# Scattering scaled expert results to token order beside the next block, with a second projection bank in layer 0

## The chip, the cores and the metric

One core of one Trainium2 chip runs the kernel. Its engines are TensorE (PE in the profile: matrix products, with its weight loads as PEld), VectorE (DVE), ScalarE (ACT), GpSimd (POOL, which also issues indirect DMAs, that is gathers and scatters by a list of rows) and SyncE (SP, which issues all other DMAs). The metric is the time of one execution on the device in microseconds; lower is better.

## The reference

Four sequences of 512 tokens with 256 features go through two layers. Each adds a layer-normalised branch to x.

```
x = x + layernorm(attention_A(layernorm(x)))          # 16 heads of 128, causal, rotary, biases
x = x + layernorm(block_B(layernorm(x)))

block_B(x):  h = x + attention(rmsnorm(x), ...)       # 32 heads of 64, causal
             return h + moe(rmsnorm(h), ...)

moe(t):      probs = softmax(t @ gate_w);  topw, topi = top_k(probs, 2)
             topw = topw / sum(topw)
             up = t @ w1[e];  gated = relu(up) * (t @ w3[e]);  down = gated @ w2[e]      # F = 1024, 8 experts
             out = sum over the two chosen experts e of topw[e] * down[e]
```

## The kernel before

**Attention.** Layer 0 and layer 1 are 16 steps each. A step is a pair of a sequence and a group of heads; layer 0 has 16 score units per step (256 units in all), layer 1 has 32. For a unit, TensorE writes scores to one of four score banks (`score_bank[unit % N_SCORE]`), VectorE masks them and takes the maximum, ScalarE takes the exponential, TensorE turns the probabilities and multiplies them by the values. Beside the units run the projections of the next step (`project`, L817 to L819, taken by ScalarE at L1094) and the output product of the last one (`output`, L905 to L907, added by VectorE into `acc` at L1542). Both use one and the same PSUM bank (`x_banks`, one bank), so each waits until the one before has been taken. What runs beside which unit is written in tables of (what, step, unit): `OWN`, `ROUTE`, `BEGIN`, and, for the last sequence, `ROUTE_LATE`, whose numbers are block and slot of the expert stage. Each engine walks through these tables in the same order.

**Routing.** For each sequence b the tokens' rows are normalised (`rtok`), turned, multiplied by the gate weights and ranked; each token gets two slots (`slot_of[0]`, `slot_of[1]`), one in the list of each of its two experts, and POOL writes the rows of `rtok` to `slot_rows` in memory with 8 indirect DMAs per sequence (`scatter`). The lists are padded to blocks of 256 slots: 23 blocks. A table (`table_early`, `table_late`) tells which expert and which rows each block has. The shares of the two experts are kept in `share`.

**Expert blocks.** Each of the 23 blocks has 8 slots of work, f = 0 to 7. In each, TensorE multiplies the block's tokens by a part of w1 and w3 (L998 to L1000: high by high, low by high, high by low half of the fp32 values) and the gated rows of an earlier slot by w2 (L1012 to L1016). ScalarE makes high halves, VectorE and POOL make low halves: POOL `w13_lo` (L729, 128x512, three per block) and `w2_lo` (L785, 128x256, eight per block). VectorE takes the result of block j-1 in slot 3 of block j (`take_result`, a copy of 128x512 out of PSUM, L1627) and the turned tokens of block j+1 in slot 6 (`take_block`, `slot_lo`, L1504). Tokens, results and weights have two buffers each, by the parity of the block. SyncE loads for block j the weights (L538 twice 1 MB, L542 1 MB), then the tokens of the block (`slot_tok`, L550, 256 KB), and stores the result of block j-2 (L555, 256 KB) over the block's own rows in `slot_rows`. The memory of `slot_tok` lies in a region that attention uses until its end, so the first load of tokens waits for attention's last output product to be turned (`o_psum_ready`). Blocks 0 to 3 are written out, since the last sequence is still being routed beside them; most others run in loops.

**The end.** Once all results are stored, POOL gathers for each of the 16 token tiles the row of each of its two slots (32 indirect DMAs, L801) into `rows_all` and `second_rows` (the latter in the space of `w_even`). For each of the four sequences VectorE adds both, scaled by `share` (L1680), to `acc`, takes moments (L1283, L1292), normalises (L1670) and adds to x (L1673), which SyncE stores (L598). The final normalisation of a sequence is issued after the moments of the next.

## Time and profile before

| what | us |
|---|---|
| median of 3 runs | 2008.36 (2005.55 to 2010.58) |
| the profiled execution | 2006.41 |
| its span, from the first to the last instruction | 2004.7 |
| of it layer 0 (35 to 657 us) | 622 |
| layer 1 (657 to 1497) | 840 |
| passage to the experts, blocks 0 to 3 (1497 to 1605) | 108 |
| blocks 4 to 22 (1605 to 1944) | 339 |
| end (1944 to 2004.7) | 60.7 |

In the whole span TensorE is busy for 1828.3 us (91%), VectorE 1572.5 (78%), ScalarE 1314.4 (66%), POOL 832.5 (42%). The mean granted TensorE clock is 0.974 of full speed. Times in the rows below are microseconds from the span's start; L numbers are lines of the kernel. A number in brackets behind a row is the time its engine stood idle ahead of it, with the engine and instruction that ended the idle time. SPq is SyncE's queue.

### The profile page before, as it was taken

The numbers are of one execution on the slowest core, as the hardware profiler recorded it, in microseconds if no ns is written. First come the engines' busy times: TensorE is split into PE (matmuls) and PEld (weight loads), VectorE is DVE, ScalarE is ACT, GpSimd is POOL, SyncE is SP. The second block draws the span as 40 slices with busy tenths as digits, with TensorE's granted clock in tenths as the row PEclk, the third lists the DMA queues.
The fourth block names the chain that finished last, engine by engine and source line by source line (L and its number), as shares of the span: only waits on it lengthen the run. The fifth ranks groups of instructions, "written<-read, shape, count | busy, mean of one in ns | idle before, by whom it ended". The sixth has DMA issues, their size and how long they took to land.

```text
span 2004.7 us, 37625 instructions
## 1 busy us (share of the span) xinstructions
PE 1828.3 (91%) x11636; PEld 1381.1 (69%) x11636; DVE 1572.5 (78%) x4278; ACT 1314.4 (66%) x3744; POOL 832.5 (42%) x1004
## 2 busy tenths in 40 slices
PE   5999999999999999999999999999988799999970
PEld 3677777777767666566656565666558799999970
DVE  6988988997896788788878878887866677777756
ACT  3666656656666777778677867777765477777750
POOL 5534534543553342224132323222305555555545
PEclk9999999999999999999999999999999899999995
DMA  3111311221110000000010001000114456655523
GB/s 103 66 59 59 115 59 58 88 87 59 54 53 27 27 27 28 27 28 27 28 48 27 27 27 48 28 27 11 53 74 146 161 198 214 220 212 203 190 85 112
DMA packets 88030, 160.05 MB, mean 80 GB/s; under 512 B 5184, under 2 KB 60992, under 8 KB 87872
## 3 DMA queue, kind: packets, MB, share of 16 engines
q1 hardware_dynamic: 84800, 149.72, 21.7%
q0 software_dynamic: 3072, 8.39, 1.3%
q8 instruction: 78, 1.28, 0.3%
q14 instruction: 80, 0.66, 0.1%
HBM read 127.16 MB, written 30.93 MB: 79 GB/s over the span
## 4 chain that ended last, share of the span: by engine, by line
PE 60%; DVE 22%; ACT 8%; issue 6%; POOL 2%; DMA 1%; ACTq 0%; POOLq 0%; SPq 0%; DVEq 0%
PE bank L890 7%; PE bank L875 6%; PE bank L867 5%; PE bank L998 4%; PE bank L1000 4%; PE bank L999 4%; PE bank L885 4%; DVE negmax L1350 4%; DVE probs L1526 4%; PE bank L905 3%; PE bank L906 3%; PE bank L907 3%; DVE oT_lo L1531 3%; DVE times_sin L1321 2%; PE bank L851 2%
## 5 line engine op out<-in xcount | busy, mean ns | idle before, releaser
L1117 ACT ACTIVATE probs<-bank,negmax 128x128 f32<-128x128 f32 (+3 forms) x768 | 410.8, 535 | 281.7 <-DVE negmax L1350 276.7
L1128 ACT ACTIVATE probsT<-bank 128x128 f32<-128x128 f32 (+3 forms) x768 | 339.5, 442 | 129.5 <-PE bank L875 125.7
L1350 DVE TENSOR_REDUCE negmax<-bank 128x1 f32<-128x128 f32 (+3 forms) x768 | 372.8, 486 | 19.1 <-PE bank L852 18.9
L875 PE MATMUL bank<-identity,probs 128*128 128x128 f32 x1920 | 337.2, 283 | 39.9 <-ACT probsT L1128 33.9
L875 PEld LDWEIGHTS bank<-identity,probs 128*128 128x128 f32 x1920 | 213.5, 142 | 217.0 <-issue 105.9
L1526 DVE TENSOR_SCALAR probs<-probs,rinv 128x128 f32<-128x128 f32 (+3 forms) x768 | 360.6, 470 | 0.1
L665 POOL TENSOR_TENSOR w_lo<-w_qkv,w_hi 128x256 fp32r<-128x256 f32 x192 | 162.5, 846 | 413.6 <-ACT w_hi L1056 410.1
L998 PE MATMUL bank<-slot_hi,w_hi 128*128 128x256 f32 x736 | 211.1, 287 | 17.5 <-POOL w_lo L729 12.1
L1341 DVE TENSOR_TENSOR bank<-bank,causal 128x128 f32<-128x128 f32 x512 | 149.8, 293 | 94.0 <-PE bank L867 92.4
L679 POOL TENSOR_TENSOR times_cos<-projected,cosT 128x512 f32<-128x512 f32 x80 | 118.2, 1478 | 227.6 <-ACT projected L1094 225.8
L999 PE MATMUL bank<-slot_lo,w_hi 128*128 128x256 f32 x736 | 210.1, 285 | 0.0
L1000 PE MATMUL bank<-slot_hi,w_lo 128*128 128x256 f32 x736 | 210.0, 285 | 0.0
L867 PE MATMUL bank<-k_both,qT 64*128 64x128 f32 (+3 forms) x1024 | 208.5, 484 | 1.3 <-ACT probs L1117 1.3
L851 PE MATMUL bank<-kT,qT 128*128 128x128 f32 (+3 forms) x512 | 180.4, 435 | 0.0
L817 PE MATMUL bank<-hT_hi,w_hi 128*128 128x512 f32 x384 | 171.4, 446 | 8.6 <-ACT projected L1094 4.5
L1636 DVE TENSOR_TENSOR gated<-bank,rectified 128x256 f32<-128x256 f32 x184 | 77.3, 420 | 118.5 <-ACT rectified L1242 117.7
L1242 ACT ACTIVATE rectified<-bank 128x256 f32<-128x256 f32 x184 | 70.7, 384 | 141.5 <-PE bank L1000 141.4
L905 PE MATMUL bank<-wo_hi,oT_hi 128*128 128x256 f32 x512 | 150.6, 294 | 9.7 <-ACT projected L1094 5.3
L1117 ACT ACTIVATION_READ_ACCUMULATOR probs<-bank,negmax 128x1 f32 x768 | 158.7, 207 | 0.0
L890 PE MATMUL bank<-probsT,v 128*64 128x512 f32 (+3 forms) x1024 | 158.0, 452 | 0.7 <-ACT probsT L1128 0.7
L998 PEld LDWEIGHTS bank<-slot_hi,w_hi 128*128 128x128 f32 x736 | 143.1, 194 | 18.4 <-issue 14.4
L819 PE MATMUL bank<-hT_hi,w_lo 128*128 128x512 f32 x384 | 155.0, 404 | 0.0
(195 smaller groups left out, 4509.3 us busy)
## 6 DMA issues: line engine op xcount, KB each, us to landing
w_even<-w_in_dram SPq DMA_DIRECT2D x36, 1024.0 KB, 7.1
w_odd<-w_in_dram SPq DMA_DIRECT2D x33, 1024.0 KB, 7.0
slot_rows<-router_T SPq DMA_DIRECT2D x35, 512.0 KB, 5.5
w_qkv<-wa_in_dram SPq DMA_DIRECT2D x16, 768.0 KB, 4.4
w_qkv<-wb_in_dram SPq DMA_DIRECT2D x16, 768.0 KB, 4.4
w_o<-oa_in_dram SPq DMA_DIRECT2D x16, 512.0 KB, 4.2
w_o<-ob_in_dram SPq DMA_DIRECT2D x16, 512.0 KB, 5.4
slot_tok<-slot_rows SPq DMA_DIRECT2D x23, 256.0 KB, 8.3
```

The lines of the kernel that those rows point to most:

```text
L851: pe.matmul(dst[:, 0:w], qT[:, h, q * P:w], kT[:, step % 2, 0:w], start=True, stop=False)
L867: pe.matmul(score_bank[(unit + i) % N_SCORE][:, 0:w], qT[rows, j, q * P:w], k_both[rows, step % 2, j // 2, 0:w], start=True, stop=True).th ...
L875: mm = pe.transpose(turn_bank[unit % N_TURN][:, k * P:(k + 1) * P], probs[:, unit % N_PROB, k * P:(k + 1) * P], identity[:, :])
L890: mm = pe.matmul(o_bank[i * D2:(i + 1) * D2, k * P:S], v[:, step % 2, k, kv * D2:(kv + 1) * D2], probsT[:, j % 2, i, k, k * P:S], start=(k ...
L905: pe.matmul(half, oT_hi[:, j, rows], wo_hi[:, j, :], start=(j == 0), stop=False)
L998: pe.matmul(half, w13_hi[:, n, k, cols], slot_hi[:, par, k, :], start=(k == 0), stop=False)
L999: pe.matmul(half, w13_hi[:, n, k, cols], slot_lo[:, par, k, :], start=False, stop=False)
L1000: mm = pe.matmul(half, w13_lo[:, n, k, cols], slot_hi[:, par, k, :], start=False, stop=(k == KT - 1))
L1117: act.activation(probs[:, i, 0:w], score_bank[unit % N_SCORE][:, 0:w], ACT.Exp, bias=negmax[:, i:i + 1], accum_out=rowsum[:, i:i + 1]).the ...
L1128: act.activation(probsT[:, j % 2, i, 0:q + 1, q * P:(q + 1) * P], turn_bank[unit % N_TURN][:, 0:(q + 1) * P].rearrange("p (k n) -> p k n", ...
L1350: dve.tensor_reduce(negmax[:, i:i + 1], score_bank[unit % N_SCORE][:, 0:(query_tile(unit) + 1) * P], AX_X, ALU.max, negate=True).then_inc( ...
L1526: dve.tensor_scalar(probs[:, i, 0:w], probs[:, i, 0:w], rinv[:, i:i + 1], None, ALU.mult)\
```

## The change

1. Results. `take_result` no longer copies: it multiplies each half of the block's result by the share of each slot (`block_share`), two TENSOR_SCALAR. `send_result` on POOL then scatters the two halves with two indirect DMAs to `token_rows` in memory, which has a row for each (choice, token) and spare rows for empty slots. Row numbers and shares travel beside the tokens: `marks` (row number and share of each token and choice) is scattered to `slot_marks` by a second indirect DMA beside each scatter of rows, SyncE loads `block_marks` behind each `slot_tok`, and `take_block` makes `result_row` and `block_share` of it by two operations of 128x2. Since these are overwritten there, `take_block` of block j+1 first waits until both sends of block j-1 have landed (`result_stored`). POOL sends after the last `w2_lo` of a block, which itself now waits for the result of the block before. SyncE stores no results.
2. The end. Eight direct loads of 512 KB from `token_rows` take the place of the 32 gathers, and each sequence has two plain sums of 128x1024 in place of eight scaled ones of 128x256.
3. `slot_tok` has memory of its own; the wait for `o_psum_ready` before its first load is gone.
4. Layer 0 has three score banks and two banks for projection and output, layer 1 four and one as before. At the layer's boundary two waits are added.
5. Scatters of the first three sequences move from a step's second half to the next step; the last sequence's routing moves one to two slots earlier, and its scatters are spread over all 8 slots of block 2. In block 0 the first `w13_lo` of POOL moves in front of the `w2_lo`.
6. Once, in setup: POOL makes the row numbers (two iotas, a memset, two casts), SyncE clears `slot_marks`.

The diff, cut to its core:

```diff
-N_SCORE = 4
-N_X = 1
+N_SCORE = (3, 4)
+N_X = (2, 1)
...
-         ("ranks", 2, 10), *spread("route_slots", 2, (12, 13, 15)),
-         *spread("scatter", 2, (18, 21, 22, 24, 26, 27, 29, 30)))
+         ("ranks", 2, 12), *spread("route_slots", 2, (13, 14, 15)),
+         *spread("scatter", 3, (2, 3, 4, 5, 6, 13, 14, 16)))
...
-ROUTE_LATE = (*spread("route_rows", 0, (1, 1, 2, 2)), ("route_turn", 0, 4, 0), ("route_turn", 0, 5, 1),
-              ("logits", 0, 7), ("route_logits", 1, 0), ("route_exp", 1, 1), *spread("route_top", 1, (2, 3, 4, 5)),
-              ("ranks", 1, 6), *spread("route_slots", 1, (7, 8, 9)), *spread("scatter", 2, (1, 1, 2, 2, 3, 3, 4, 4)),
-              *spread("table_late", 2, (2, 3, 4, 5)))
+ROUTE_LATE = (*spread("route_rows", 0, (1, 1, 2, 2)), ("route_turn", 0, 3, 0), ("route_turn", 0, 4, 1),
+              ("logits", 0, 5), ("route_logits", 0, 6), ("route_exp", 0, 7), *spread("route_top", 1, (0, 1, 2, 3)),
...
+X_INDEX = [n % N_X[0] for n in range(len(FIRST_TILES))]
+for slot in sorted(EVENTS):
+    for event in EVENTS[slot]:
+        if event in X_NUMBER:
+            X_INDEX.append(X_NUMBER[event] % N_X[int(slot >= start_of(FIRST))])
...
+def x_before(number):
+
+    return max(n for n in range(number) if X_INDEX[n] == X_INDEX[number])
+
+
+def score_index(unit):
+    return unit % N_SCORE[layer(place_of(unit)[0])]
...
-        score_bank, x_banks, turn_bank, o_bank = bank[0:4], (bank[7],), bank[4:6], bank[6]
+        score_bank, x_banks, turn_bank, o_bank = bank[0:4], (bank[7], bank[3]), bank[4:6], bank[6]
...
+        token_rows = nc.dram_tensor("token_rows", (TOPK * T + SLOT_ROWS, H), F32).ap()
...
+            def clear_marks():
+                sp.wait_ge(marks_ready, 2)
+                sp.dma_start(slot_marks.rearrange("(p r) m -> p r m", p=P), empty[:, :, :]).then_inc(rows_cleared, 16)
...
-            def store_result(j, rows, par):
-                sp.wait_ge(result_ready, RESULT0 + j + 1)
-                sp.dma_start(slot_rows[rows, :].rearrange("(a p) h -> p a h", p=P),
-                             result[:, par, :, :]).then_inc(result_stored[par], 16)
+                sp.dma_start(block_marks[:, par, :, :], slot_marks[rows, :].rearrange("(a p) m -> p a m", p=P))\
+                    .then_inc(block_loaded[par], 16)
...
-                sp.wait_ge(scattered[b], 16 * TOPK * QT)
-            sp.wait_ge(o_psum_ready, OPSUM0 + QTILES * STEPS)
+                sp.wait_ge(scattered[b], 32 * TOPK * QT)
...
+                sp.wait_ge(block_T_ready, j - 1)
                 load_block(rows, par)
-                store_result(j - 2, rows_before, par)
...
+            for par in range(2):
+                sp.wait_ge(result_stored[par], 16 * SA * ((BLOCKS + 1 - par) // 2))
+            for b in range(B):
+                for n, dst in enumerate((rows_all[:, :, :], second_rows)):
+                    at = n * T + b * S
+                    sp.dma_start(dst[:, tiles_of(b), :], token_rows[at:at + S, :].rearrange("(i p) h -> p i h", p=P))\
+                        .then_inc(gathered[b], 16)
...
+                pool.indirect_dma_start(out=slot_marks, out_offset=bass.IndirectOffsetOnAxis(
+                    ap=slot_of[n][:, i:i + 1], axis=0), in_=marks[:, i, n, :], in_offset=None)\
+                    .then_inc(scattered[b], 16)
+                sent[b] += 2
...
+            def send_result(j, par):
+
+                for a in range(SA):
+                    pool.indirect_dma_start(out=token_rows, out_offset=bass.IndirectOffsetOnAxis(
+                        ap=result_row[:, par, a:a + 1], axis=0), in_=result[:, par, a, :], in_offset=None)\
+                        .then_inc(result_stored[par], 16)
+
             def split_expert(j, par, beside=False):
                 for f in range(FT):
-                    if f in POOL_LOW and not (isinstance(j, int) and j == 0 and f < SPLIT_LAG):
+                    if f in POOL_LOW:
                         split_low(j, par, f)
-                    pool.wait_ge(w2_high_ready, FT * j + f + 1)
-                    pool.tensor_tensor(w2_lo[:, f, :], w2[par][:, f, :], w2_hi[:, f, :].bitcast(F32), ALU.subtract)\
-                        .then_inc(w2_ready, 1)
+                    if f == FT - 1:
+                        pool.wait_ge(result_ready, RESULT0 + j)
+                    split_down(j, par, f)
                     if beside:
                         route(LAST_SLOT + FT * j + f)
-
-            for j in range(PEELED + 1):
+                send_result(j - 1, 1 - par)
+
+            split_low(0, 0, POOL_LOW[1])
+            for f in range(FT):
+                if f == SPLIT_LAG:
+                    split_low(0, 0, POOL_LOW[2])
+                split_down(0, 0, f)
...
-            for i in range(TILES):
-                for n, dst in enumerate((rows_all[:, :, :], second_rows)):
-                    pool.indirect_dma_start(out=dst[:, i, :], out_offset=None, in_=slot_rows,
-                                            in_offset=bass.IndirectOffsetOnAxis(ap=slot_of[n][:, i:i + 1], axis=0))\
-                        .then_inc(gathered[i // QT], 16)
+            pool.wait_ge(result_ready, RESULT0 + BLOCKS)
+            send_result(BLOCKS - 1, 0)
...
+                pe.wait_ge(probs_ready, PROBS0 + unit + 1 - N_SCORE[0])
...
+                if unit == start_of(FIRST):
+                    pe.wait_ge(probs_ready, PROBS0 + unit)
+                elif unit == start_of(FIRST) + 2:
+                    pe.wait_ge(*emptied(max(n for n in range(X_ALL) if X_INDEX[n] == 1)))
+                pe.wait_ge(probs_ready, PROBS0 + unit + 2 - N_SCORE[1])
...
+            def take_block(j, par, sent_before):
                 dve.wait_ge(block_high_ready, j + 1)
+                if not (isinstance(sent_before, int) and sent_before == 0):
+                    dve.wait_ge(result_stored[par], 16 * SA * sent_before)
+                dve.tensor_copy(result_row[:, par, :], block_marks[:, par, :, 0])
+                dve.tensor_copy(block_share[:, par, :], block_marks[:, par, :, 1])
...
-                dve.tensor_copy(result[:, par, :, :], down_bank[par][:, :].rearrange("p (a h) -> p a h", a=SA))\
-                    .then_inc(result_ready, 1)
+                if not (isinstance(stored_before, int) and stored_before == 0):
+                    dve.wait_ge(result_stored[par], 16 * SA * stored_before)
+                for a in range(SA):
+                    ins = dve.tensor_scalar(result[:, par, a, :], down_bank[par][:, a * H:(a + 1) * H],
+                                            block_share[:, par, a:a + 1], None, ALU.mult)
+                ins.then_inc(result_ready, 1)
...
-                dve.wait_ge(gathered[b], 16 * TOPK * QT)
-                for n, rows in enumerate((rows_all[:, :, :], second_rows)):
-                    for i in batch(b):
-                        ins = dve.scalar_tensor_tensor(out=acc[:, i, :], in0=rows[:, i, :], scalar=share[n][:, i:i + 1],
-                                                       in1=acc[:, i, :], op0=ALU.mult, op1=ALU.add)
-                    link(ins)
+                dve.wait_ge(gathered[b], 16 * TOPK)
+                for rows in (rows_all[:, :, :], second_rows):
+                    at = tiles_of(b)
+                    link(dve.tensor_tensor(acc[:, at, :], acc[:, at, :], rows[:, at, :], ALU.add))
```

POOL in blocks 0 and 1 of the expert stage, before. `w_lo` is any low half of weights, of the even or odd buffer; L729 is w13, L785 is w2.

```order
L624 TENSOR_TENSOR inv_r<-inv_r,newton 128x4
L785 TENSOR_TENSOR w_lo<-w_even,w_hi 128x256 x4
L729 TENSOR_TENSOR w_lo<-w_even,w_hi 128x4x128
L785 TENSOR_TENSOR w_lo<-w_even,w_hi 128x256 x2
L729 TENSOR_TENSOR w_lo<-w_even,w_hi 128x4x128
L785 TENSOR_TENSOR w_lo<-w_even,w_hi 128x256 x2
L785 TENSOR_TENSOR w_lo<-w_odd,w_hi 128x256
L729 TENSOR_TENSOR w_lo<-w_odd,w_hi 128x4x128
L785 TENSOR_TENSOR w_lo<-w_odd,w_hi 128x256 x3
```

The same place afterwards (L767 is w13, L827 is w2):

```order
L659 TENSOR_TENSOR inv_r<-inv_r,newton 128x4
L767 TENSOR_TENSOR w_lo<-w_even,w_hi 128x4x128
L827 TENSOR_TENSOR w_lo<-w_even,w_hi 128x256 x4
L767 TENSOR_TENSOR w_lo<-w_even,w_hi 128x4x128
L827 TENSOR_TENSOR w_lo<-w_even,w_hi 128x256 x4
L827 TENSOR_TENSOR w_lo<-w_odd,w_hi 128x256
L767 TENSOR_TENSOR w_lo<-w_odd,w_hi 128x4x128
L827 TENSOR_TENSOR w_lo<-w_odd,w_hi 128x256 x3
```

The w13 half now stands ahead of the first four w2 halves. And POOL in block 2 before, from the block's first row (`w_even`):

```order
L785 TENSOR_TENSOR w_lo<-w_even,w_hi 128x256
L729 TENSOR_TENSOR w_lo<-w_even,w_hi 128x4x128
L785 TENSOR_TENSOR w_lo<-w_even,w_hi 128x256
L711 DMA slot_rows<-rtok,slot_of 18176x256 x2
L785 TENSOR_TENSOR w_lo<-w_even,w_hi 128x256
L711 DMA slot_rows<-rtok,slot_of 18176x256 x2
L785 TENSOR_TENSOR w_lo<-w_even,w_hi 128x256
L711 DMA slot_rows<-rtok,slot_of 18176x256 x2
L729 TENSOR_TENSOR w_lo<-w_even,w_hi 128x4x128
L785 TENSOR_TENSOR w_lo<-w_even,w_hi 128x256
L711 DMA slot_rows<-rtok,slot_of 18176x256 x2
```

And afterwards, from the row ahead of the same one. `result,result_row` is the send of block 0's result, which ends block 1 (that of block 1's ends block 2 in the same way), `marks` the new scatter beside each one of rows:

```order
L833 DMA token_rows<-result,result_row 22272x256 x2
L827 TENSOR_TENSOR w_lo<-w_even,w_hi 128x256
L746 DMA slot_rows<-rtok,slot_of 18176x256
L749 DMA slot_marks<-marks,slot_of 18176x2
L767 TENSOR_TENSOR w_lo<-w_even,w_hi 128x4x128
L827 TENSOR_TENSOR w_lo<-w_even,w_hi 128x256
L746 DMA slot_rows<-rtok,slot_of 18176x256
L749 DMA slot_marks<-marks,slot_of 18176x2
L827 TENSOR_TENSOR w_lo<-w_even,w_hi 128x256
L746 DMA slot_rows<-rtok,slot_of 18176x256
L749 DMA slot_marks<-marks,slot_of 18176x2
```

A pair of sends per block and 8 more scatters have come in, and the scatters begin in the block's first slot. SyncE at the end, before, from the last block's tokens on:

```order
L550 ISA
L550 DMA slot_tok<-slot_rows 128x2x256
...
L555 DMA slot_rows<-result 128x2x256
L598 DMA result_dram<-x 128x4x256 x4
```

and afterwards (rows_all and w_even are the two places for a sequence's rows):

```order
L584 ISA
L584 DMA slot_tok<-slot_rows 128x2x256
L586 ISA
L586 DMA block_marks<-slot_marks 128x2x2
L628 DMA rows_all<-token_rows 128x4x256
L628 DMA w_even<-token_rows 128x4x256
...
L633 DMA result_dram<-x 128x4x256 x4
```

The stores of results are gone and eight loads stand between the last block's tokens and the final stores. VectorE in one `take_block`, with what stands around it, afterwards:

```order
L1685 TENSOR_TENSOR gated_lo<-gated,gated_hi 128x256
L1567 CAST result_row<-block_marks 128x2
L1568 COPY block_share<-block_marks 128x2
L1570 SCALAR_TENSOR_TENSOR slot_lo<-bank,ln_w,slot_hi 128x256 x2
L1577 REGISTER_ALU
L1578 TENSOR_TENSOR w_lo<-w_odd,w_hi 128x4x128
```

The CAST and the COPY are new; the other rows stood in this order before.

## Rows read from the trace of the kernel before

**Rows 1.** Windows: stretch, its length, then busy us by engine.

```profile
35.00:657.00 622.00, 598.55 (x3278) 445.95 (x3277) 534.18 (x1151) 386.74 (x1067) 295.56 (x327) 1.00 0.19 64
...
1497.00:1605.00 108.00, 86.31 (x653) 84.99 (x654) 67.29 (x167) 56.97 (x150) 55.88 (x62) 0.91 0.44 152
1605.00:1944.00 339.00, 338.56 (x2828) 338.26 (x2826) 244.43 (x457) 241.45 (x641) 190.83 (x205) 1.00 0.55 191
1944.00:2004.70 60.70, 0.00 (x0) 0.00 (x0) 32.89 (x97) 0.82 (x4) 31.86 (x32) 0.53 0.36 108
```

**Rows 2.** Chain of waits, the end: start us, us, what.

```profile
1943.60 0.70 DVE result L1627
...
1946.86 1.00 POOL rows_all L801
...
1987.08 2.85 DMA w_even<-slot_rows,slot_of
```

**Rows 3.** Timeline, VectorE, the end: start us, us, instruction, [idle before].

```profile
1958.53 1.67 DVE L1680 SCALAR_TENSOR_TENSOR acc<-rows_all,share,acc 128x256 f32<-128x256 f32 x4 [14.24 <-DMA w_even<-slot_rows,slot_of]
...
1963.80 0.17 DVE L1606 TENSOR_SCALAR square<-mv 128x4 f32<-128x4 f32 x1
...
1989.95 1.67 DVE L1680 SCALAR_TENSOR_TENSOR acc<-rows_all,share,acc 128x256 f32<-128x256 f32 x4 [0.69 <-DMA w_even<-slot_rows,slot_of]
...
1997.12 1.23 DVE L1673 TENSOR_TENSOR x<-x,acc 128x1024 f32<-128x1024 f32 x1
1998.26 0.17 DVE L1666 RECIPROCAL inv<-root 128x4 f32<-128x4 f32 x1
```

**Rows 4.** DMA issues: out<-in, queue, count, KB each, median us to landing.

```profile
slot_tok<-slot_rows SPq DMA_DIRECT2D x23, 256.0 KB, 8.3
...
slot_rows<-rtok,slot_of POOLq DMA_INDIRECT x32, 2.4
```

**Rows 5.** Landing of line 538, 1 MB twice, in block 20.

```profile
DMA to landing us min/median/max: 4.8/5.9/6.9
```

**Rows 6.** Waits (total us, times, longest) and timeline, passage to the experts.

```profile
PE bank L998 <- POOL w_lo L729: 12.1, 2, 8.8
...
PE bank L940 <- DMA slot_tok<-slot_rows: 3.4, 1, 3.4
...
1561.28 1.10 POOL L711 DMA_INDIRECT slot_rows<-rtok,slot_of  x1 [9.09 <-DVE slot_of L1417]
...
1579.76 1.29 POOL L729 TENSOR_TENSOR w_lo<-w_odd,w_hi 128x512 fp32r<-128x512 f32 x1
...
1589.42 0.28 PE L998 MATMUL bank<-slot_hi,w_hi 128*128 128x256 f32 x1
```

**Rows 7.** Waits of TensorE, 0 to 35 us, then layer 0.

```profile
PE bank L817 <- ACT projected L1094: 2.3, 3, 0.8
...
PE bank L905 <- ACT projected L1094: 5.3, 7, 0.9
...
PE bank L817 <- DVE acc L1542: 2.3, 11, 0.2
```

**Rows 8.** Timeline, block 20, VectorE, SyncE and TensorE.

```profile
1898.21 0.68 DVE L1627 COPY result<-bank 128x512 f32<-128x512 f32 x1
...
1901.11 0.89 SPq L538 DMA_DIRECT2D w_even<-w_in_dram  x2
...
1904.88 0.88 DVE L1504 SCALAR_TENSOR_TENSOR slot_lo<-bank,ln_w,slot_hi 128x256 fp32r<-128x256 f32 x2 [0.19 <-ACT slot_hi L1165]
...
1906.10 0.28 PE L998 MATMUL bank<-slot_hi,w_hi 128*128 128x256 f32 x1
```

**Rows 9.** Timeline, the end: POOL, SyncE, VectorE.

```profile
1976.38 1.60 POOL L801 DMA_INDIRECT w_even<-slot_rows,slot_of  x1 [0.30 <-issue]
...
1977.19 24.52 SPq L598 DMA_DIRECT2D result_dram<-x  x4
...
1980.86 1.67 DVE L1680 SCALAR_TENSOR_TENSOR acc<-rows_all,share,acc 128x256 f32<-128x256 f32 x4 [3.71 <-DMA w_even<-slot_rows,slot_of]
```

97 lines of the change are left out of this document (55 added, 42 removed).

## The prediction, made before the changed kernel ran

> **What bounds the kernel now.** I read the kernel first as stages [rows 1]. In layer 0 TensorE works 598.55 of 622 us, in expert blocks 4 to 22 it works 338.56 of 339: there it alone sets the time, and what the change takes from other engines is worth nothing. The passage from attention to experts, 1497 to 1605 us, leaves TensorE idle 21.7 of 108 us. The end, 1944 to 2004.7 us, has no matrix work at all. So three stages can gain, and the block stage can only lose.
>
> **The end (removed: 32 gathers; added: 2 scatters, 8 loads, cheaper sums).** Before, the last result is copied at 1943.60, its store lands, and POOL issues 32 indirect gathers from 1946.86 to 1987.08, one each 40.22 / 31 = 1.30 us; the last lands 2.85 us later [rows 2]. VectorE could take more: its four batches each begin as their gathers arrive, with the last at 1989.95 and then the final normalisation and store [rows 3]. The chain is thus POOL's issue rate.
>
> Afterwards: the copy becomes two scaled moves of 128x256, about 0.42 us each from rows of like size, so the result is ready at about 1944.4. POOL's sends start at 1944.45 and 1945.75 (one cadence of 1.30), and land 2.4 us after the second, the median of a scatter to memory [rows 4]: 1948.15. Then SyncE loads 8 times 512 KB, two for a batch. For the first pair, 1 MB with more queued behind it, I take the least landing of a 1 MB load beside others, 4.8 us [rows 5]; the other end is 6.9 of the same row. First pair: 1952.95. Batch 0 took 1958.53 to 1963.80 + 0.17 = 5.44 us with two groups of four scaled sums, 1.67 each and 0.04 between; now each is one sum of 128x1024, 1.23 us by the residual sum of that shape [rows 3]: 3.41 becomes 2.49, so 5.44 becomes 4.52. A later batch with its neighbour's final part took 1998.26 - 1989.95 = 8.31, now 7.39. After 1998.26 come the last final part and the store, 2004.7 - 1998.26 = 6.44. Sum: 1952.95 + 4.52 + 3 x 7.39 + 6.44 = 1986.1, against 2004.7: **-18.6** (with 6.9 for the first pair -16.5; with loads that land in 4.1 and 7.0 per batch, -20.5). Loads are not the next bound: a pair comes each 2 to 4 us, VectorE needs 7.39. VectorE is now late next.
>
> **The passage to the experts (moved: routing events, scatters, POOL's splits; removed: a wait; added: 8 more indirect DMAs and sends).** Four stalls stand there [rows 6]. (a) TensorE waits 3.4 us for slot_tok, since SyncE held its load back until the attention output was turned, because slot_tok shared memory with attention. It no longer does. Between 0 and 3.4 comes back; what is late next is the low half of attention's output, a single VectorE operation that is nearly done, so I take 2.7. (b) TensorE waits twice, 12.1 us in all, for POOL's low half of w13: about 3.3 in block 0 slot 4, 8.8 in block 2. The first goes with the new order (the w13 half in front of the four w2 halves) and half a us of it may stay; with (a) everything from block 1 on is some 6.3 us earlier. (c) In block 2 POOL stands idle 9.09 us for slot_of and starts its scatters at 1561.28. Routing is two slots earlier (2 x 2.2 us, a block of 339 / 19 = 17.8 us by 8) and 6.3 us shifted: slots come at about 1550.6. But now POOL has more: from 1561.28 to the end of block 3's first w13 half, 1579.76 + 1.29 = 1581.05, were 19.8 us with 8 scatters; with 16 DMAs and the two sends of block 1 that is ten more, 10 x 1.30 = 13.0, and about 2.2 for two splits that formerly lay ahead: 35.0, to 1585.6. That half is wanted by block 3's slot 1, 1589.42 before. So TensorE is held to 1589.42 - 1585.6 = 3.8 us of gain, not to the 15 that three vanished stalls would suggest: **-4** (if the 8-byte DMAs issue in half the time -8; if they take twice as long, TensorE's wait moves but the gain is gone, and -1 stays from the start). The late table (excess about 2.4 in block 3's start) hides behind the same wait.
>
> **Layer 0 (a score bank becomes a second projection bank).** At the start three projections wait for ScalarE to empty the only bank, 2.3 us. Later TensorE waits 2.3 us in 11 places for the output sum (L1542) and 5.3 in 7 places at L905 for the projection [rows 7]; outputs also need oT_lo, which comes only a little before the bank, so I count 2.3 + 2.3 + about 2, **-6.6**. Against it: scores of unit n now wait for the exponential of n-3, not n-4. With about 622 / 256 = 2.43 us per unit the third one back is over 1 us early in all but a few units; I take +0.6, up to +4. Net **-6** (range -9 to -2).
>
> **Small work added.** Setup on POOL (two counts, two casts, a memset) lies beside attention where POOL is idle half the time: 0 to 1, taken 0.5. In attention B the 24 extra mark DMAs and the moved scatters of batches 0 to 2 sit on POOL with over ten units until their readers: 0, bounds -2 and +2. In each expert block VectorE gets a cast and a copy of 128x2 before slot_lo. slot_lo began at 1904.88, ran 0.88 for its two halves, and TensorE began the next block at 1906.10 [rows 8]: slack 0.34 us. Two tiny operations of 0.1 to 0.2 us use it up: 0 to 0.2 per block, some 19 blocks: **+2**. The two scaled moves cost 0.16 us more than the copy, in front of an idle stretch: nothing. POOL's two sends per block, 2 x 1.30, meet a POOL that works 190.83 of 339 us [rows 1]; 18 x 2.6 = 47 more still leaves it 100 us idle: nothing, but a w13 half stands behind the wait for result_ready if the result is late. The mark loads are two small transfers behind slot_tok, whose 8.3 us landing [rows 4] ends some 6 us before it is turned: nothing.
>
> **The new wait, on which all depends.** take_block(j+1), VectorE, slot 6 of block j, now waits until both sends of block j-1 have landed, because it overwrites their row numbers. Behind it on VectorE stand slot_lo of the next block and then the low half for slot 0; TensorE waits for slot_lo with 0.35 us of slack. In block 20 the result is ready at 1898.21 + 0.84 = 1899.05; the last w2 half of POOL (0.8) comes first, the sends issue at about 1899.9 and 1901.2, and would land 2.4 later, 1903.6, in front of 1904.88: 1.3 us of slack. But SyncE issues 3 MB of weights from 1901.11 [rows 8], into the same time. A row shows what then happens at least once: the gather issued at 1976.38, just ahead of a 512 KB store at 1977.19, was used only at 1980.86, 4.48 us later [rows 9], where the last one took 2.85 [rows 2]. That is 1.6 us more, beside a transfer of 2.9. In my forecast the sends slip in between the packets of the loads and lose less than 1.3 us: cost 0.
> The Trainium skill (DMA: Bandwidth & Descriptors, Queues, rings and completion order) says that each DMA engine takes turns between its queue rows and drains a whole packet before it switches. By that rule a send waits for packets, not for a load, and the sum would stay as it is. The row of 4.48 us speaks against the rule here, since one store put that gather off by more than half of the store's own length; going by the row is rival B, 19 us more.
>
> **Sum.** -18.6 - 4 - 6 + 0.5 + 2 = -26.1: span 1978.6; the profiled execution was 2006.41 with a span of 2004.7, 1.7 around it: 1980.3. The median of the three runs, 2008.36, lies 2 us over the profiled one; I go half way: **1981** (own range 1972 to 1989).
>
> **Rivals.**
> B: the sends pass only once the first 1 MB load is through. It lands 4.8 us after 1901.11 [rows 5], at 1905.9; take_block then starts 1905.95 and not 1904.88, and with 0.35 less slack and 0.3 of small work TensorE waits 1.0 us per block, 19 blocks: +19, **2000**. For: the 4.48 us gather. Against: the send is issued at the same moment as the load, not after it.
> C, the other side: the sends wait for two loads, or for all, as the gather waited for the end of its store. Two end at about 1901.5 + 6.9 = 1908.4: 3.5 us per block, 19 blocks, +66, **2047**; all, with slot_tok at 1903.91 + 8.3 = 1912.2, give +7.3 per block, **2119**. It turns slower from 1.4 us per block on (27 of gain over 19 blocks). For: a 512 KB store held a whole gather. Against: here the requests are many and not one, and the DMA engines are busy 0.55 of that stage [rows 1].
> D: the loads and the DMAs do fine, but three score banks make TensorE wait (up to +4), and the passage gives nothing as POOL's chain of 18 DMAs replaces the wait: **1990**.
>
> **Chances.** A 0.38, B 0.30, C 0.21, D 0.11. Under 0.3% (6 us) nothing can be told from no change, so faster means below 2002.3: A, D nearly whole, and two thirds of B, 0.67. Same: most of the rest of B and bits of D and C, 0.10. Slower: C and the upper edge of B, 0.23. The range takes in A, B and D and leaves C out: 1968 (end -20.5, bank -9, passage -8, no small work) to 2012 (B at 1.6 us per block).
>
> **What would show it.** The last batch's sums should start 28.7 us after the last result is taken, and the span should end 42.5 us after it (1943.60 to 2004.7, 61.1, before). Gaps at L940 and block 0's slot 4 gone, one POOL wait left in blocks 2 or 3. In blocks 4 to 22 a block takes 339 / 19 = 17.8 us [rows 1] and stays so if A holds; under B it is 18.8 and the new wait appears on VectorE with a DMA as releaser, under C over 21. Layer 0 near 616 us, with waits on L1542 and L1094 gone from projections. I am wrong if the period grows, if the first pair of loads takes over 7 us, or if score matmuls begin to wait for exponentials.

## The result and the profile afterwards

The changed kernel takes 2103.55 us (median of four, 2095.22 to 2108.45) against 2008.11 us: ratio 1.0471, 95% interval 1.0435 to 1.0507, slower. The forecast was 1981 with a range to 2012; the time lies between the two prices of rival C (2047 and 2119), which had a chance of 0.21.

The profiled execution took 2108.45 us, span 2106.6. These are starts of TensorE's work, read from both timelines (us from the span's start):

| | before | after | change of the stretch ahead |
|---|---|---|---|
| first scores of layer 0 | 34.8 | 32.1 | -2.7 |
| first scores of layer 1 | 657.5 | 648.2 | -6.6 |
| last scores of layer 1 | 1485.7 | 1479.9 | +3.5 |
| block 5, first up product | 1622.7 | 1639.0 | +22.1 |
| last product of block 22 | 1943.3 | 2062.5 | +102.9 |
| end of the span | 2004.7 | 2106.6 | -17.3 |

Two of the three gains came, in layer 0 and at the end, and the expert blocks took 125 us back, in the passage and after it. A block lasted 17.71 us and now lasts 23.89 (blocks 5 to 21). The same in the windows of the kernel afterwards (columns as in [rows 1]; the passage no longer ends at 1605, so the third and fourth stretch split otherwise than before):

```profile
35.00:657.00 622.00, 602.39 (x3314) 448.95 (x3313) 525.50 (x1170) 389.87 (x1080) 302.21 (x334) 1.00 0.19 64
...
1497.00:1605.00 108.00, 77.95 (x563) 76.36 (x562) 60.38 (x161) 49.07 (x132) 62.83 (x69) 0.84 0.40 130
1605.00:2065.00 460.00, 393.17 (x2881) 389.50 (x2880) 239.39 (x524) 245.79 (x653) 237.82 (x251) 0.87 0.42 145
2065.00:2106.60 41.60, 0.00 (x0) 0.00 (x0) 28.82 (x72) 0.82 (x4) 0.96 (x1) 0.54 0.47 158
```

In the block stage TensorE is busy 393.17 of 460 us, where it was 338.56 of 339. Two things stand there: 67 us without work, and nearly the same products (2881 records against 2828; this window also holds the end of block 3) kept it busy for 393 us and not 339, at a mean granted clock of 0.87 and not 1.00. DMA share and GB/s fell (0.42 and 145, from 0.55 and 191): so more bytes are not the reason. One block from the timeline and the chain shows both. First POOL, SyncE, VectorE and TensorE between 1868 and 1879 us, in order of time for each engine:

```profile
1867.62 1.04 POOL L827 TENSOR_TENSOR w_lo<-w_even,w_hi 128x256 fp32r<-128x256 f32 x1 [1.23 <-DVE result L1693]
1868.82 0.98 POOL L833 DMA_INDIRECT token_rows<-result,result_row  x1 [0.16 <-issue]
1870.10 1.20 POOL L833 DMA_INDIRECT token_rows<-result,result_row  x1 [0.30 <-issue]
...
1869.55 0.90 SPq L572 DMA_DIRECT2D w_even<-w_in_dram  x2
1870.66 0.37 SPq L576 DMA_DIRECT2D w_even<-w_in_dram  x1
...
1872.65 1.00 DVE L1685 TENSOR_TENSOR gated_lo<-gated,gated_hi 128x256 fp32r<-128x256 f32 x1
1877.05 0.17 DVE L1567 CAST result_row<-block_marks 128x2 uint32<-128x2 f32 x1 [3.39 <-DMA token_rows<-result,result_row]
...
1877.19 0.87 DVE L1570 SCALAR_TENSOR_TENSOR slot_lo<-bank,ln_w,slot_hi 128x256 fp32r<-128x256 f32 x2
...
1878.31 0.55 PE L1059 MATMUL bank<-slot_hi,w_hi 128*128 128x256 f32 x1 [3.67 <-DVE slot_lo L1570]
```

Read it so: POOL's last w2 low half (1867.62) ends, the first send is issued, SyncE is released by the same low half and issues 3 MB of weights from 1869.55, and the second send follows at 1870.10. VectorE is done with its products at 1873.65 and then stands for 3.39 us until that second send has landed. TensorE stands 3.67 us for slot_lo. The chain of waits, from the send on (start us, us, what):

```profile
1870.10 6.85 DMA token_rows<-result,result_row
1877.05 0.17 DVE result_row L1567
...
1878.31 0.55 PE bank L1059
1878.87 0.21 PE bank L1060
...
1883.56 0.21 PE bank L1061
1883.77 0.12 PE bank L1059
...
1884.01 0.12 PE bank L1061
```

The send takes 6.85 us from issue to landing. And behind the standstill the products are 0.21 us apart until 1883.77, then 0.12: 5.46 us at the lower of the two clock levels (1.2 of 2.4 GHz) for what takes 3.1 at the upper one, 26 products. Over blocks 5 to 21 the standstill is 3.3 to 3.8 us, 3.5 in the mean, and the slow stretch 5.3 to 5.9 us, which costs 2.3 to 2.4: together 5.9 of the 6.2 us that a block has become longer (23.89 - 17.71). These rows do not place the last 0.3.

In blocks 4 to 22 the first send of a block landed in 2.4 to 3.6 us, in most of them in 2.5; the second took 6.6 to 7.1, but for the last two blocks, behind which no loads of weights are issued: there it took 2.6 and 3.0. Landings (min, median, max) of the first send of this block, then of its second:

```profile
DMA to landing us min/median/max: 2.5/2.5/2.5
...
DMA to landing us min/median/max: 6.9/6.9/6.9
```

What the second send waits for stands in the queues' packets (queue, packets, MB, share of the 16 DMA engines), first from 1871.3, where its issuing instruction has ended, to 1874 us, then from 1874 to 1877. q1 is SyncE's queue, q0 POOL's:

```profile
q1 hardware_dynamic: 254, 0.99, 97.8%
...
q1 hardware_dynamic: 339, 1.07, 88.5%
q0 software_dynamic: 48, 0.13, 10.9%
```

For 2.7 us the 16 engines served only the loads' packets, 254 of them; all 48 packets of the second send came after 1874.

The end in VectorE's timeline: the last result, the first batch's sum, the last batch's sum and the last addition to x.

```profile
2062.80 0.88 DVE L1693 TENSOR_SCALAR result<-bank,block_share 128x256 f32<-128x256 f32 x2 [1.27 <-PE bank L1077]
2073.13 1.23 DVE L1747 TENSOR_TENSOR acc<-acc,rows_all 128x1024 f32<-128x1024 f32 x1 [9.45 <-DMA w_even<-token_rows]
...
2092.80 1.22 DVE L1747 TENSOR_TENSOR acc<-acc,rows_all 128x1024 f32<-128x1024 f32 x1
...
2102.02 1.23 DVE L1740 TENSOR_TENSOR x<-x,acc 128x1024 f32<-128x1024 f32 x1
```

From the last result to the last batch's sums are 30.0 us (28.7 forecast), to the span's end 43.8 (42.5 forecast, 61.1 before). The sum takes 1.23 us as counted; the first pair of loads came 1 us later than counted, and VectorE waited 0.3 us more for the second pair.

### The profile page after: what moved, and what is told of

Read it like the earlier page. It is cut to its first block, busy times and chain, and to the rows that moved or that the text cites. A ratio compares the mean times of both kernels' runs of the same rounds, so it can differ in the third digit from the quotient of the medians.

```text
span 2106.6 us, 37687 instructions
## 1 busy us (share of the span) xinstructions
PE 1877.1 (89%) x11636; PEld 1429.2 (68%) x11636; DVE 1547.3 (73%) x4323; ACT 1311.9 (62%) x3744; POOL 885.9 (42%) x1055
## 4 chain that ended last, share of the span: by engine, by line
PE 59%; DVE 16%; ACT 7%; DMA 7%; issue 6%; POOL 3%; POOLq 0%; DVEq 0%; SPq 0%; ACTq 0%
PE bank L937 8%; DMA token_rows<-result,result_row 7%; PE bank L952 7%; PE bank L947 6%; PE bank L909 5%; PE bank L929 5%; PE bank L967 3%; PE bank L1059 3%; PE bank L968 3%; PE bank L969 3%; PE bank L875 3%; PE bank L876 3%; PE bank L877 3%; PE bank L1060 3%; PE bank L1061 3%
## 5 line engine op out<-in xcount | busy, mean ns | idle before, releaser
L1592 DVE TENSOR_SCALAR probs<-probs,rinv 128x128 f32<-128x128 f32 (+3 forms) x768 | 351.4, 458 | 0.1
L1059 PE MATMUL bank<-slot_hi,w_hi 128*128 128x256 f32 x736 | 231.4, 314 | 92.9 <-DVE slot_lo L1570 82.6
L1059 PEld LDWEIGHTS bank<-slot_hi,w_hi 128*128 128x128 f32 x736 | 161.3, 219 | 97.4 <-issue 86.4
L1060 PE MATMUL bank<-slot_lo,w_hi 128*128 128x256 f32 x736 | 226.7, 308 | 0.0
L1061 PE MATMUL bank<-slot_hi,w_lo 128*128 128x256 f32 x736 | 225.8, 307 | 0.0
L714 POOL TENSOR_TENSOR times_cos<-projected,cosT 128x512 f32<-128x512 f32 x80 | 122.9, 1536 | 215.0 <-ACT projected L1155 213.1
L909 PE MATMUL bank<-kT,qT 128*128 128x128 f32 (+3 forms) x512 | 183.0, 439 | 8.2 <-ACT probs L1178 5.4
L1060 PEld LDWEIGHTS bank<-slot_lo,w_hi 128*128 128x128 f32 x736 | 161.6, 220 | 0.0
L1061 PEld LDWEIGHTS bank<-slot_hi,w_lo 128*128 128x128 f32 x736 | 160.3, 218 | 0.0
```

What stands on the lines that cost most here:

```text
L909: pe.matmul(dst[:, 0:w], qT[:, h, q * P:w], kT[:, step % 2, 0:w], start=True, stop=False)
L1059: pe.matmul(half, w13_hi[:, n, k, cols], slot_hi[:, par, k, :], start=(k == 0), stop=False)
L1060: pe.matmul(half, w13_hi[:, n, k, cols], slot_lo[:, par, k, :], start=False, stop=False)
L1061: mm = pe.matmul(half, w13_lo[:, n, k, cols], slot_hi[:, par, k, :], start=False, stop=(k == KT - 1))
L1592: dve.tensor_scalar(probs[:, i, 0:w], probs[:, i, 0:w], rinv[:, i:i + 1], None, ALU.mult)\
```

## The experiments

Twelve kernels. The period below is the mean from block 5 to block 21. Medians are compared with the kernel before on the same chip: 2006.1 us beside e1 to e4, 2007.8 beside e5 to e8, 2005.9 beside e9 to e12.

**First: is it the wait behind the second send?**

```diff
             def take_block(j, par, sent_before):
                 dve.wait_ge(block_high_ready, j + 1)
-                if not (isinstance(sent_before, int) and sent_before == 0):
-                    dve.wait_ge(result_stored[par], 16 * SA * sent_before)
-                dve.tensor_copy(result_row[:, par, :], block_marks[:, par, :, 0])
-                dve.tensor_copy(block_share[:, par, :], block_marks[:, par, :, 1])
+                dve.tensor_copy(kept_marks[:, par, :, :], block_marks[:, par, :, :])
...
             def take_result(j, par, stored_before):
...
+                dve.tensor_copy(result_row[:, par, :], kept_marks[:, par, :, 0])
```

> Edit: the changed kernel, but take_block copies the marks into a buffer of VectorE's own and waits for no send; the row numbers are cast in take_result, behind its old wait for the send of two blocks before. Theory T1 (the new wait in take_block stands behind the second send, which is held up by the weight loads, and the low TensorE clock behind each stall is its consequence): period of blocks 4 to 22 back from 23.9 to 17.8 us, about 1980 us in all, the second send still landing near 6.9 us after its issue. Rival T2 (the added DMAs and VectorE work slow the block stage by themselves, or the clock is low for another reason): period stays above 20 us, over 2030 us.

```diff
                     if f == FT - 1:
                         pool.wait_ge(result_ready, RESULT0 + j)
+                        pool.tensor_tensor(nothing[:, :], ln_w[:, 2, 0:1], ln_w[:, 2, 1:2], ALU.add)
+                        send_result(j - 1, 1 - par)
                     split_down(j, par, f)
...
-                send_result(j - 1, 1 - par)
```

> Edit: the changed kernel, but POOL issues the two sends ahead of the block's last w2 low half and not behind it (a tiny add carries the wait for the result). SyncE's weight loads are released by that low half, so they now come behind both sends. T1: both sends land within 3 us, the wait in take_block is gone, period 17.8 us, about 1982 us. T2 (sends into rows of memory are slow whenever VectorE or TensorE is busy): the second send lands at 6 to 7 us as before, about 2100 us.

```diff
                 e = expert_of(j)
+                sp.wait_ge(result_stored[1 - par], 16 * SA * sent)
                 load_w13(e, par)
```

> Edit: the changed kernel, but SyncE issues a block's weight loads only when the sends of three blocks before have landed. Same collision removed from the other side: the wait in take_block stays as it is. T1: both sends land within 3 us, no stall in take_block, loads about 2 to 3 us later with some 5 us of slack in front of ScalarE, period 17.8 us, 1980 to 1990 us. T2: about 2100 us.

```diff
-N_SCORE = (3, 4)
-N_X = (2, 1)
+N_SCORE = (4, 4)
+N_X = (1, 1)
```

> Edit: e1_rows_kept with the banks of the kernel before (four score banks and one projection bank in both layers). It prices that part alone: against e1_rows_kept layer 1 should begin some 9 us later (648.2 in the changed kernel, 657.5 before) and the whole take 6 to 9 us more, about 1988. If the banks were worth nothing in the end (the gain given back in layer 1, which took 3.4 us longer in the changed kernel), 1983 or less.

| | median us (range) | ratio to before | period us | clock |
|---|---|---|---|---|
| e1_rows_kept | 2003.10 (2001.28 to 2005.86) | 0.9989 (0.9978 to 1.0001) | 18.97 | 0.977 |
| e2_send_first | 1997.85 (1995.14 to 2003.29) | 0.9958 (0.9946 to 0.9969) | 18.76 | 0.980 |
| e3_loads_late | 2015.03 (2013.32 to 2015.91) | 1.0043 (1.0027 to 1.0058) | 19.32 | 0.977 |
| e4_kept_old_banks | 2011.02 (2009.62 to 2012.46) | 1.0025 (1.0015 to 1.0034) | 18.97 | 0.979 |

Landings of the sends in blocks 4 to 22 (min, median, max), first e1 (wait gone, order kept), then e2 (sends first), then e3 (loads late):

```profile
DMA to landing us min/median/max: 2.5/5.0/7.0
...
DMA to landing us min/median/max: 2.4/2.4/2.4
...
DMA to landing us min/median/max: 2.4/2.5/2.7
```

T1 holds as far as it goes. With the wait gone the second send is as late as ever (up to 7.0 us) and nobody cares; with the order of sends and loads turned round, from POOL's side or from SyncE's, every send lands in 2.4 to 2.7 us, though VectorE is busier than in the changed kernel (in e2 197 of 260 us, there 239 of 460). So the delay comes from the loads and not from the sends, T2 is out, and the low clock is gone in all three. The wait cost 5 us of the 6.2 per block. But T1 said 17.8 and 1980, and a block took 18.8 to 19.3. From 1.1 (e2) to 1.6 us (e3) per block was something else. e4, with the banks of before, takes 7.9 us more than e1 by the medians and 9.2 by the profiled spans, as expected.

It stands in e1's rows of the tiny copy of the marks (in e3 the CAST of take_block takes as long, 1386 ns at the median): its durations in blocks 4 to 22 (ns, min/median/max), and POOL's and VectorE's timelines at one of them.

```profile
L1565 DVE COPY kept_marks<-block_marks x15: 760/1387/1389, 1650.0 to 1915.8; 128x4 f32<-128x4 f32 x15
...
1876.25 1.31 POOL L767 TENSOR_TENSOR w_lo<-w_odd,w_hi 128x512 fp32r<-128x512 f32 x1
1877.50 2.48 POOL L827 TENSOR_TENSOR w_lo<-w_odd,w_hi 128x256 fp32r<-128x256 f32 x3
...
1876.87 1.00 DVE L1682 TENSOR_TENSOR gated_lo<-gated,gated_hi 128x256 fp32r<-128x256 f32 x1
1877.80 1.39 DVE L1565 COPY kept_marks<-block_marks 128x4 f32<-128x4 f32 x1
1879.10 0.86 DVE L1567 SCALAR_TENSOR_TENSOR slot_lo<-bank,ln_w,slot_hi 128x256 fp32r<-128x256 f32 x2
```

512 numbers take up to 1.39 us. In the changed kernel the like COPY, of 128x2, took 0.16 at the median, since by the time its send had landed POOL had nothing to do. Here POOL's low halves run beside it. gated_lo, too, takes 1.00 instead of 0.41 and ends 0.3 us after POOL's operation.

**Second: is it POOL beside the copy?**

```diff
-                dve.tensor_copy(kept_marks[:, par, :, :], block_marks[:, par, :, :])
+                dve.tensor_reduce(kept_marks[:, par, :, :], block_marks[:, par, :, :].unsqueeze(3), AX_X, ALU.max)
```

> Edit: e1_rows_kept, where the tiny copy of the marks (128x4, 1.39 us at the median in blocks 4 to 22, though an equal operation beside an idle POOL takes 0.16) is written as a TENSOR_REDUCE over an axis of length one: the same values by another instruction. Theory T3 (the COPY has to wait until POOL's low half that runs beside it is done, and only the instruction kinds COPY and CAST wait so; the 1.26 us by which a block of e1_rows_kept is longer than before are that wait): the operation takes 0.15 to 0.3 us, period 17.7 to 17.9 instead of 18.97 us, about 1981 us. Rival T4 (whatever stands there waits, for the marks' load or for the memory): 1.3 us again, period 19, 2003 us.

> Edit: e2_send_first (sends ahead of the last w2 low half, wait kept), with the CAST and the COPY of take_block each written as a TENSOR_REDUCE over an axis of length one. T3: CAST goes from 0.70 to about 0.16 us, period from 18.76 to 17.8 us, from 1998 to about 1980 us. T4: 1998 us.

> Edit: e6_first_reduce with three score banks but one projection bank in layer 0: it takes the price of the third bank apart from the worth of the second projection bank (the two together gave 8 us between e1_rows_kept and e4_kept_old_banks). If three banks cost what their waits show in the changed kernel (TensorE on ScalarE's exponential at L909, 5.4 us), layer 1 begins 4 to 6 us later than with the banks of before, at 660 to 662 us, and the whole is 13 to 15 us over e6_first_reduce. If they cost nothing, layer 1 begins at 656 us and the whole is 8 or 9 over it.

> Edit: e6_first_reduce with the table of the last sequence's routing as in the kernel before (scatters two by two in block 2's slots 1 to 4, routing one or two slots later). If the moved table is worth something in the passage, block 5 starts 2 to 6 us later and the whole takes that much more; if POOL's 16 scatters set the time there in either order, 0 to 2 us.

e6 has the same edit for both tiny operations of take_block; e7 is `N_X = (1, 1)`; e8 is the old `ROUTE_LATE`.

| | median us (range) | ratio to before | period us | first scores of layer 1 | block 5 |
|---|---|---|---|---|---|
| e5_kept_reduce | 1986.97 (1985.98 to 1987.99) | 0.9896 (0.9879 to 0.9912) | 18.03 | 647.2 | 1616.2 |
| e6_first_reduce | 1985.80 (1983.72 to 1987.06) | 0.9888 (0.9871 to 0.9904) | 18.19 | 646.6 | 1612.4 |
| e7_first_three_one | 1996.37 (1993.83 to 1997.83) | 0.9943 (0.9926 to 0.9959) | 18.19 | 655.3 | 1621.6 |
| e8_first_old_routing | 1994.25 (1993.28 to 1996.12) | 0.9932 (0.9915 to 0.9948) | 18.19 | 648.5 | 1621.5 |

The tiny operation in e5, and result_row in e2 and then in e6 (ns, min/median/max):

```profile
L1565 DVE TENSOR_REDUCE kept_marks<-block_marks x16: 143/143/145, 1651.2 to 1921.6; 128x4 f32<-128x4 f32 x16
...
L1569 DVE CAST result_row<-block_marks x16: 699/701/709, 1647.5 to 1928.9; 128x2 uint32<-128x2 f32 x16
...
L1569 DVE TENSOR_REDUCE result_row<-block_marks x16: 141/143/143, 1647.6 to 1920.5; 128x2 uint32<-128x2 f32 x16
```

The same values by another kind of instruction, at the same place: 143 ns each time, 0.94 us less per block in e5 and 0.57 in e6. So T4 is out, and T3 holds for these two operations. Its numbers were too good: it said 17.7 to 17.9 us and about 1981, and 18.03 and 18.19 us came, 1987 and 1986. Two parts of T3 are not shown. It had the COPY wait for the one low half beside it, but 1.39 us are longer than the low half of 128x256 that ran when the COPY began (0.96 us). And it had only COPY and CAST wait, but gated_lo is a TENSOR_TENSOR. e7 says that three score banks cost nothing before layer 1: it begins at 655.3 with one projection bank and three score banks, at 656.0 with one and four (e4). The waits on ScalarE's exponential that the changed kernel shows (5.4 us at L909) add nothing there. The second projection bank is worth 9 us before layer 1 (655.3 against 646.6) and 10.6 in all by the medians, 9.1 by the profiled spans. e8 says that the moved routing table is worth 5.7 us between layer 1's last scores and block 5 (141.5 against 135.8) and 8.4 in all; the rest, 3.4 us of the spans, lies ahead of it, in stretches whose code is the same.

**Third: what is left, and what does a standstill cost?**

> Edit: e5_kept_reduce with the tiny TENSOR_REDUCE of the marks behind slot_lo and not in front of it; a semaphore of its own tells SyncE that the marks are taken. If the 0.32 us by which a block of e5_kept_reduce (18.03) is still longer than before (17.71) is the tiny operation on the path to slot_lo: period 17.7 to 17.8, 5 us less, about 1982 us. If it is something else (POOL's work, the DMAs beside it): 18.0 and 1987 us.

> Edit: e5_kept_reduce with two idle TENSOR_REDUCE of 128x1024 in front of slot_lo (about 1.1 us each, results unused): TensorE is made to stand still some 2 us per block. It asks what a standstill costs beyond its own length. If TensorE comes back at full clock, as behind the 1.4 us stalls of e3_loads_late: matmuls 0.12 us apart behind it, period 18.03 + about 2.1 = 20.1 us. If the low clock seen behind the 3.9 us stalls of the changed kernel comes here too: 0.21 us apart for some 5 us, period 22 or more.

> Edit: the same with four such operations: a standstill of some 4.3 us, like the one in the changed kernel but with no DMA in it. If the low clock follows a long standstill whatever its cause, matmuls come 0.21 us apart for about 5 us behind it and the period is 18.03 + 4.3 + 2.3 = 24.6 us, near the 23.9 of the changed kernel. If the low clock came from the DMAs or the weight loads beside it: 22.3 us.

> Edit: e9_marks_behind with the sends ahead of the last w2 low half as in e2_send_first. The best version by what is known: sends land in 2.4 us and nothing waits for them. If nothing but the wait counted, equal to e9_marks_behind within 2 us (about 1982); if sends among the loads hold the loads back too, up to 3 us less.

```diff
                 ins.then_inc(block_T_ready, 1)
+                dve.tensor_reduce(kept_marks[:, par, :, :], block_marks[:, par, :, :].unsqueeze(3), AX_X, ALU.max)\
+                    .then_inc(marks_taken, 1)
```

The delay of e10 and e11, in front of slot_lo (2 or 4 times):

```diff
+                for n in range(2):
+                    dve.tensor_reduce(spent[:, par, n, :], x[:, 0:4, :], AX_X, ALU.max)
```

| | median us (range) | ratio to before | period us |
|---|---|---|---|
| e9_marks_behind | 1983.63 (1981.48 to 1985.55) | 0.9883 (0.9863 to 0.9902) | 17.98 |
| e12_behind_first | 1987.40 (1986.84 to 1988.25) | 0.9901 (0.9884 to 0.9918) | 18.15 |
| e10_delay_two | 2038.56 (2 runs) | 1.0157 (1.0129 to 1.0184) | 20.46 |
| e11_delay_four | 2114.63 (2 runs) | 1.0536 (1.0506 to 1.0566) | 23.94 |

TensorE behind the standstill, in e10 and then in e11 (timeline), and the window 1700 to 1900 of each (columns as in [rows 1]). For e10 the rows are of two blocks:

```profile
1811.33 0.36 PE L1060 MATMUL bank<-slot_hi,w_hi 128*128 128x256 f32 x1 [2.36 <-DVE slot_lo L1570]
...
1811.76 0.28 PE L1060 MATMUL bank<-slot_hi,w_hi 128*128 128x256 f32 x1
1811.88 0.28 PE L1061 MATMUL bank<-slot_lo,w_hi 128*128 128x256 f32 x1
...
1851.92 0.55 PE L1060 MATMUL bank<-slot_hi,w_hi 128*128 128x256 f32 x1 [2.36 <-DVE slot_lo L1570]
...
1852.70 0.41 PE L1060 MATMUL bank<-slot_hi,w_hi 128*128 128x256 f32 x1
1852.91 0.41 PE L1061 MATMUL bank<-slot_lo,w_hi 128*128 128x256 f32 x1
...
1700.00:1900.00 200.00, 176.34 (x1446) 174.60 (x1445) 147.40 (x284) 124.59 (x333) 121.65 (x128) 0.99 0.51 184
```

```profile
1812.34 0.55 PE L1060 MATMUL bank<-slot_hi,w_hi 128*128 128x256 f32 x1 [4.61 <-DVE slot_lo L1570]
...
1813.33 0.41 PE L1061 MATMUL bank<-slot_lo,w_hi 128*128 128x256 f32 x1
1813.54 0.41 PE L1062 MATMUL bank<-slot_hi,w_lo 128*128 128x256 f32 x1
...
1815.46 0.28 PE L1078 MATMUL bank<-w_hi,gated_lo 128*128 128x256 f32 x1
...
1700.00:1900.00 200.00, 163.06 (x1257) 161.67 (x1256) 142.91 (x262) 108.04 (x288) 104.05 (x109) 0.93 0.41 148
```

A standstill of 2.36 us costs its own length in most blocks: the products behind it are 0.12 us apart, clock 0.99, period 18.03 + 2.4. But in 3 of 19 blocks (TensorE back at 1688.20, 1851.92 and 1974.70) they are 0.21 us apart for some 3 us all the same. One of 4.61 us brings the low clock in every block: clock 0.93, period 18.03 + 5.9. Yet the slow stretch behind it is 3.1 to 3.6 us from block 5 on (here until 1815.46) and not the 5 us that I expected, shorter than behind the shorter standstill of the changed kernel. That both have a period of 23.9 is chance: 4.6 + 1.3 us here, 3.5 + 2.4 there.

The windows show when the clock fell, in the changed kernel (1877 to 1878) and in e11 (1811 to 1812, then 1812 to 1813):

```profile
1877.00:1878.00 1.00, 0.00 (x0) 0.00 (x0) 0.95 (x5) 0.00 (x0) 0.00 (x0) 0.50 1.08 384
...
1811.00:1812.00 1.00, 0.00 (x0) 0.00 (x0) 1.00 (x3) 0.00 (x0) 0.00 (x0) 1.00 1.10 390
1812.00:1813.00 1.00, 0.66 (x3) 0.69 (x4) 1.00 (x4) 0.00 (x0) 0.00 (x0) 0.52 1.08 380
```

In the changed kernel the granted clock was 0.50 a whole microsecond before TensorE came back at 1878.31; in e11 it was still 1.00 up to 1812 and fell as TensorE came back, at 1812.34. The DMA engines are as busy in e11's standstill as in the other, and so they are in e10's (share 1.01 between 1808.9 and 1811.3): the delay takes away the wait for a DMA, not the DMAs. So it is shown that a standstill of VectorE's making, with no DMA waited for, brings the low clock, and with the same loads e1, e2, e3 and e5, whose standstills last 1.4 us or less, show no slow stretch. Why the clock falls earlier in one kernel than in the other, and behind only some standstills of 2.1 to 2.4 us, stays open. No run has standstills between 2.4 and 3.3 us in blocks 4 to 22.

e9 gives 0.05 us per block and not 0.3; its 3 us against e5 are mostly an earlier block 5 (1612.8 against 1616.2). The tiny operation was not what was left. What is left shows in its timeline, POOL first and then VectorE:

```profile
1808.02 1.30 POOL L768 TENSOR_TENSOR w_lo<-w_even,w_hi 128x512 fp32r<-128x512 f32 x1
...
1808.64 1.03 DVE L1684 TENSOR_TENSOR gated_lo<-gated,gated_hi 128x256 fp32r<-128x256 f32 x1
1809.60 0.47 DVE L1567 SCALAR_TENSOR_TENSOR slot_lo<-bank,ln_w,slot_hi 128x256 fp32r<-128x256 f32 x1
```

gated_lo takes 1.03 us beside POOL's operation where it took 0.42 at this place in the kernel before (at 1904.27, POOL between two operations), and slot_lo stands behind it. The sends have moved POOL's low halves by their own length, so another VectorE operation meets them. That this is the rest of 0.27 us is read from the rows; no run removed it. In e12 the order of e2 brings nothing on top: it costs 0.17 us per block and 3.8 us in all, more than the 2 us that I had allowed, and no run says why.

## Why the prediction was wrong, point by point

**The step that failed** is the one headed "The new wait, on which all depends": "In my forecast the sends slip in between the packets of the loads and lose less than 1.3 us: cost 0." The place, the queue behind it and the slack were right; the choice between the rivals was not. The second send, due in 2.4 us, took 6.9. Its landing, 1876.95, lies between those of the first load and of the second: the row shows 5.4 us for the one issued at 1869.55 and 7.8 for the other, 1875.0 and 1877.8.

```profile
DMA to landing us min/median/max: 5.4/6.6/7.8
```

So rival B's and C's pictures were both coarse (it waits neither for just one load nor for all), but C's mechanism, a send that waits behind more than one load, and its price of 3.5 us per block (3.3 to 3.8 measured) were right. I had the row that said so: the gather of 4.48 us [rows 9]. I set it aside with "here the requests are many and not one"; that was an argument, not a row. And I took the moment of the sends against that of the loads as chance. It is fixed by the program: the instruction that releases the loads is the low half right ahead of the sends on POOL, so the second send comes 0.55 us behind the first load in every block. The order of POOL and the wait in `next_block` would have shown it.

The rule of the Trainium skill (DMA: Bandwidth & Descriptors, Queues, rings and completion order) by which an engine takes turns after each packet did not give the time here: the send took 4.5 us beyond 2.4, and in the 2.7 us in which none of its packets was served the 16 engines went through 254 others, 0.17 us for one.

**What no step had: the clock.** I priced a standstill at its own length. Behind 3.3 to 3.8 us TensorE came back at half its clock and kept it for 5.3 to 5.9 us, 2.3 us or a little more per block, some 40 us over 17 blocks. Behind 1.4 us (e3) it never did, behind 2.4 (e10) in 3 blocks of 19. Rival C with this term would have been 5.8 us per block, 19 blocks, 2091. That the measured time lies between C's two prices is therefore in part luck: neither held this term.

**A term mis-sized: "small work added", +2.** I gave a cast and a copy of 128x2 at most 0.2 us and a third of a us of slack. Beside POOL's low halves they take 0.7 to 1.39 us, 1.26 per block in e1, 21 us in all. In the changed kernel itself this was hidden by the longer wait; it was what kept the first remedy from giving more than 3 us. The Trainium skill (SBUF — State Buffer, Who interferes with whom) has it: COPY and CAST can need the port pair that VectorE shares with GpSimd, whichever engine comes first keeps the pair for its whole instruction, and tensor_reduce never needs it on trn2. The trace agrees on which kinds wait: 1387 ns against 143 ns. How long one waits it tells less simply, since 1387 ns are longer than the 0.96 us of POOL's operation beside its start. By the same page a tensor_tensor with both inputs in SBUF meets GpSimd's reads; gated_lo is one, and took 1.03 us beside POOL in e9, 0.42 in the kernel before with POOL between two operations. The sends themselves I had put at nothing, since POOL has time for them; but they shift its low halves, and if the rows of e9 are read rightly that is the 0.27 us per block that is left there.

**Layer 0**: -9.3 in all against -6 (range -9 to -2). The start gave 2.7 for 2.3; of the rest I credited too little, 4.3 for 6.6, and subtracted 0.6 for the third score bank, which cost nothing (e7). With that the first half of rival D, banks that make TensorE wait, is out; its second, a passage that gives nothing, was nearly so.

**The end**: -17.3 from the last product on, against -18.6. The sums and the chain of batches came as counted, within 0.3 us. The first pair of loads was late by 1 us: its issue began 0.3 us later than counted, at 2067.63, and it landed 5.5 us after that and not 4.8. The six loads behind it may be the reason; no run shows it.

**The passage**: the wait at L940 is gone, as said (3.4 us before, none afterwards). POOL's waits remain in three places, 7.3 us, the longest 3.0, where 12.1 were. The sum of -4 cannot be read in the changed kernel, where two blocks in the passage stand behind their sends (TensorE waits 18.0 us for slot_lo there, 12.3 at once). In e6, without those, the stretch from the last scores to block 5 takes 135.8 us against 137.0: -1.2, or about -3 without the 0.48 that each of its blocks carries. The gain is there and smaller than counted; POOL's chain of scatters and sends was, as said, late next.

**Small rest.** Layer 1 took 828 to 836 us in these kernels though its code differs in nothing but the scatters; I said 0 with bounds of 2. Its granted clock is 0.99 in the short ones (before, e1) and 0.98 in the longer (after, e5, e10). What sets that stays open.

Put together from what was measured: -9.3 in layer 0, +3.5 in layer 1, +22.1 in the passage, +102.9 in the blocks, -17.3 at the end: +101.9, the difference of the spans.

## What to carry to other kernels

Before a scatter or a small transfer is put behind a wait of a busy engine, look which bulk load the same instruction releases: here a request issued 0.55 us behind the first of three 1 MB loads landed with them, not in its own time. To turn the two round gave 5.1 us per block where something waited for the request (e2), and cost 0.17 where nothing did (e12). A wait that reuses a small buffer (here row numbers of 2 KB) is cheaper removed by a second copy than covered by slack. And the version to keep is e9: the same change with the marks kept in a buffer of VectorE's own and taken by a TENSOR_REDUCE behind slot_lo, 1983.6 us, 1.2% faster than the kernel before (ratio 0.9883, 0.9863 to 0.9902) where the change as made was 4.7% slower. e6, with the sends turned round and both marks taken by a TENSOR_REDUCE, can't be told from it: 1985.8 us, ratio 0.9888 (0.9871 to 0.9904).
